# Last cross attention of a two-layer decoder: how the softmax weights are turned and multiplied with the values

## The edit

The softmax weights of four heads lie side by side in 308 of 384 columns (the rest is zero) and are turned as three full chunks of 128, so a row of a chunk is one pair of head and context position. The values are laid out to match, once per batch: a block matrix of 384 rows x 32 columns for each group of four heads, zero outside a row's own head. Now the values are the stationary operand (128 x 32), the turned weights stream over them (128 columns), and the four groups of heads write four quarters of 32 PSUM partitions; a matrix of zeros and ones (rowHead) in place of the values gives the sums, repeated for the 8 columns of a head. The result comes out with features on partitions, so the 4 transposes and the copy behind them go. There are 24 products for each tile of tokens, each of 128 streamed columns, where there were 16 of 9 columns. They wait until all four groups of a tile have been turned. The blocked values are made ahead, in the experts of batch 0, from repeated context rows that two more loads bring.

```diff
+            sp.dma_start(rowHead[:], d["rowHead"]).then_inc(ld_rot, 16)
+            sp.dma_start(ctxRows[:], d["ctxRows"]).then_inc(ld_rot, 16)
...
+                if k == 11:
+                    dve.wait_ge(x_sampled, B * H)
+                    dve.memset(prob[:], 0.0)
+                elif k in (17, 19):
+                    i = (k - 17) // 2
+                    dve.wait_ge(ld_rot, 96)
+                    dve.wait_ge(e_kv, i + 2)
+                    dve.tensor_tensor(vBlock[:, i].rearrange("p i (g k) -> p i g k", g=4),
+                                      bank[(3, 7)[i]][:, 0:RC * P].rearrange("p (i g k) -> p i g k", i=RC, g=4),
+                                      rowHead[:].unsqueeze(2).to_broadcast([P, RC, 4, 4 * HD]),
+                                      ALU.mult).then_inc(e_vb, 1)
...
+            def value_rows(b, dst):
+                for i in range(RC):
+                    ins = with_bias(dst[:, i * P:i * P + P], ctxRows[:, b, i * P:i * P + P], ew[:, 2 * D:3 * D],
+                                    row("ev", D))
+                ins.then_inc(e_kv, 1)
...
-                for k in range(4):
-                    ins = pe.transpose(bank[pb[j % len(pb)]][0:C, k * P:k * P + P], prob[:, n % 3, k, :], ident[:])
+                for k in range(RC):
+                    ins = pe.transpose(bank[pb[j % len(pb)]][:, k * P:k * P + P], prob[:, n % 3, k * P:k * P + P],
+                                       ident[:])
...
-            def values_of(b, j):
-                for k in range(4):
-                    hh = 4 * (j % 4) + k
-                    ins = mm(bank[yb[t % len(yb)]][:, (HD + 1) * hh:(HD + 1) * (hh + 1)],
-                             probT[:, n % 2, k * P:k * P + P], ve[:, b, hh, :])
+            def values_of(b, t):
+                pe.wait_ge(e_pts, b * H + 4 * t + 4)
+                pe.wait_ge(e_vb, B)
+                if t == 2:
+                    pe.wait_ge(e_ytok, 2 * b + 1)
+                for part in range(2):
+                    for i in range(RC):
+                        for g in range(4):
+                            at = 2 * P * part + P * (t % 2)
+                            w = rowHead[:, i, :] if part else vBlock[:, b, i, 4 * HD * g:4 * HD * (g + 1)]
+                            ins = pe.matmul(bank[Y_BANKS[b][0]][4 * HD * g:4 * HD * (g + 1), at:at + P], w,
+                                            probT[:, (4 * (b * NT + t) + g) % 8, i * P:i * P + P],
+                                            start=i == 0, stop=i == RC - 1, tile_position=(0, 4 * HD * g))
...
-            def normalise(b, t):
+            def normalise(b, p):
+                y = bank[Y_BANKS[b][0]]
+                dve.wait_ge(e_yh, b * NT + 2 * p + 2)
+                link(dve.reciprocal(total[:], y[:, 2 * P:4 * P]))
+                dve.tensor_tensor(yT[:, b, 2 * p * P:2 * (p + 1) * P], y[:, 0:2 * P], total[:],
+                                  ALU.mult).then_inc(e_ytok, 1)
...
-                if k == 53:
-                    pe.wait_ge(e_ytok, NT * (b + 1))
-                    turn_tiles(bank[S_BANKS[b][0]], yTok[:, b], e_yturn)
-                elif k == 55:
-                    pe.wait_ge(e_yT, b + 1)
+                if k == 55:
+                    pe.wait_ge(e_ytok, 2 * (b + 1))
```

More of the change, by code:

```diff
@@ L24 @@
 CP = C + 1
+RC = 3
 E, F = 8, 512
@@ L140, in program @@
         ew = sb("ew", [P, 4 * D])
-        ve = sb("ve", [C, B, H, HD + 1])
         peak = sb("peak", [P, 2, 4])
-        total = sb("total", [P, 2, H])
+        total = sb("total", [P, 2 * P])
         qamax = sb("qamax", [P, 3, WQ_N // QB])
@@ L195, in program @@
         wdT, at = shared(at, [P, 3, D])
+        probT_at = at
+        probT, at = shared(at, [P, 8, RC * P])
+        vBlock, at = shared(at, [P, B, RC, D])
+        rowHead, at = shared(at, [P, RC, 4 * HD])
+        ctxRows, _ = shared(probT_at, [P, B, RC * P])
         qSilu, at = shared(0, [P, S])
@@ L207, in program @@
         qe, at = shared(at, [P, S])
-        prob, at = shared(at, [P, 3, 4, C])
-        probT, at = shared(at, [C, 2, 4 * P])
+        prob, at = shared(at, [P, 3, RC * P])
         xq, at = shared(at, [P, NT, D])
@@ L275, in program @@
             "l_rstd l_z l_zturn l_zT l_y")
-        (e_lora, e_weights, e_kv, e_kve, e_kb, e_q, e_qe, e_s, e_sub, e_exp, e_pt, e_pts, e_yh, e_ytok,
-         e_yturn, e_yT, e_y) = sems("e_lora e_weights e_kv e_kve e_kb e_q e_qe e_s e_sub e_exp e_pt e_pts e_yh "
-                                    "e_ytok e_yturn e_yT e_y")
+        (e_lora, e_weights, e_kv, e_kve, e_vb, e_kb, e_q, e_qe, e_s, e_sub, e_exp, e_pt, e_pts, e_yh, e_ytok,
+         e_y) = sems("e_lora e_weights e_kv e_kve e_vb e_kb e_q e_qe e_s e_sub e_exp e_pt e_pts e_yh "
+                                    "e_ytok e_y")
         (f_wq, f_wturn, f_wT, f_xq, f_xturn, f_xT, f_gu, f_silu, f_h, f_hq, f_hturn, f_hT, f_y, f_done) = sems(
@@ L288, in row @@
             return biases[:, ROWS[name] - ROWS["xq"]:ROWS[name] - ROWS["xq"] + n]
-        PREPARE, SETTLE, READY, TAIL = 10, 29, 18, 77
+        PREPARE, SETTLE, READY, TAIL = 10, 29, 20, 77
         EARLY, LATE = 30, 29
@@ L349, in program @@
         ROTATIONS = (27, 29, 31, 33, 35, 37, 39, 41, 43)
-        READY_AT = (28, 30, 32, 34, 36, 38, 40, 42, 44, 45, 46, 47, 48, 49, 50, 51, 53, 55)
+        READY_AT = (28, 30, 32, 34, 36, 38, 40, 42, 44, 45, 46, 47, 48, 49, 50, 51, 52, 53, 54, 55)
         def beside_samples(n, prepare, settle):
@@ L510, in _ @@
             link(pool.memset(minusHalf[:], -0.5))
-            link(pool.memset(ve[:], 1.0))
             pool.memset(ones[:], 1.0).then_inc(set_ready, 1)
@@ L589, in tail @@
                 elif k == 19:
-                    pool.wait_ge(e_kve, 2)
+                    pool.wait_ge(e_kve, 1)
                     if b:
@@ L700, in ready @@
                 elif k == 17:
-                    act.wait_ge(e_kv, 3)
+                    act.wait_ge(e_kv, 1)
                     evacuate(keT[:].rearrange("p b c -> p (b c)"), bank[7][:, 0:B * C],
                              bias=we[:, E_COLS["bk"]:E_COLS["bk"] + 1]).then_inc(e_kve, 1)
-                    act.wait_ge(set_ready, 2)
-                    evacuate(ve[:, :, :, 0:HD], bank[7][0:C, 256:256 + B * D].rearrange(
-                        "p (b h e) -> p b h e", b=B, e=HD)).then_inc(e_kve, 1)
             def silu_unit(b, i):
@@ L776, in tail @@
                     norm_evac(4, b)
-                elif k == 54:
-                    act.wait_ge(e_yturn, b + 1)
-                    evacuate(yT[:, b, :], bank[S_BANKS[b][0]]).then_inc(e_yT, 1)
                 elif k in (62, 65):
@@ L789, in tail @@
                         act.wait_ge(e_sub, n + 1)
-                        act.activation(prob[:, n % 3], prob[:, n % 3], ACT.Exp).then_inc(e_exp, 1)
+                        act.activation(prob[:, n % 3, 0:4 * C], prob[:, n % 3, 0:4 * C], ACT.Exp).then_inc(e_exp, 1)
                     j = k - 34
@@ L794, in tail @@
                         act.wait_ge(e_pt, n + 1)
-                        if n >= 2:
-                            act.wait_ge(e_yh, n - 1)
-                        evacuate(probT[:, n % 2, :], bank[PT_BANKS[b][j % len(PT_BANKS[b])]][0:C, :]).then_inc(e_pts, 1)
+                        if n >= 8:
+                            act.wait_ge(e_yh, n // 4 - 1)
+                        evacuate(probT[:, n % 8, :],
+                                 bank[PT_BANKS[b][j % len(PT_BANKS[b])]][:, 0:RC * P]).then_inc(e_pts, 1)
                 if k >= 63:
@@ L1232, in tail @@
                 elif k == 14:
-                    dve.wait_ge(ld_rot, 64)
+                    dve.wait_ge(ld_rot, 96)
                     dve.wait_ge(l_state, b + 1)
@@ L1262, in tail @@
                         soften(b, k - 31)
-                    if 0 <= k - 36 < H and (k - 36) % 4 == 3:
-                        normalise(b, (k - 36) // 4)
+                    if k in (43, 51):
+                        normalise(b, (k - 43) // 8)
                 if k == 56:
@@ L1307, in soften @@
                     dve.wait_ge(e_pt, n - 2)
-                dve.tensor_tensor(prob[:, n % 3], s3, peak[:, n % 2, :].unsqueeze(2).to_broadcast([P, 4, C]),
+                dve.tensor_tensor(prob[:, n % 3, 0:4 * C].rearrange("p (h c) -> p h c", h=4), s3, peak[:, n % 2, :].unsqueeze(2).to_broadcast([P, 4, C]),
                                   ALU.subtract).then_inc(e_sub, 1)
-            def normalise(b, t):
[L1313 to L1319, removed]
+            def normalise(b, p):
[4 more added lines that the diff above has]
+                                  ALU.mult).then_inc(e_ytok, 1)
             def quantise_x(b, h, o):
@@ L1600, in ready @@
                     pe.wait_ge(e_weights, 1)
+                    pe.wait_ge(ld_rot, 96)
                     mm(bank[7][:, 0:B * C], ew[:, D:2 * D], wx[:, X_COLS["ctx"]:X_COLS["ctx"] + B * C]).then_inc(e_kv, 1)
-                    for b in range(B):
```

(28 more changed lines are left out.)

## What the kernel has to compute

```python
x = x + L1_xattn(layernorm(x), ctx_1024)          # ctx_1024: 2 x 77 x 128
def L1_xattn(x, feature, ...):                    # H = 16 heads of D = 8
    q  = lora_linear(x, Wq, ...).reshape(B, T, 16, 8).transpose(0, 2, 1, 3)
    kv = lora_linear(feature, Wf, ...)            # keys and values, 128 columns each
    ...
    att = einsum('bhtd,bhsd->bhts', q, k) / sqrt(8)
    att = where(tril(ones(512, 77)), att, -inf)
    att = softmax(att, axis=-1)
    y = einsum('bhts,bhsd->bhtd', att, v).transpose(0, 2, 1, 3).reshape(B, T, 128)
    return lora_linear(y, Wp, ...)
x = x + L1_ffn(layernorm(x))                      # fp4-quantised MLP
```

## The kernel as it stood

| what | value |
|---|---|
| time, median of 3 | 524.45 us (521.66 to 529.21) |
| profiled execution: time / span | 524.44 us / 522.6 us |
| mean granted TensorE clock | 0.741 |
| PE busy | 399.3 us (76%) |
| PE weight loads busy | 327.1 us (63%) |
| DVE busy | 301.8 us (58%) |
| ACT busy | 143.0 us (27%) |
| chain that ended last | PE 47%, DVE 28%, issue 12%, POOL 6% |

### One profiled run, no edit

One profiled execution on the slowest core, in us unless ns is written; L12 is line 12 of the kernel. 1 busy time (PEld: TensorE's weight loads), 2 busy tenths in 40 slices (PEclk: granted clock), 3 DMA queues, 4 the chain that ended last, 5 costly groups with the idle time before them and its releaser, 6 DMA issues.

```text
span 522.6 us, 9528 instructions
## 1 busy us (share of the span) xinstructions
PE 399.3 (76%) x3795; PEld 327.1 (63%) x3795; DVE 301.8 (58%) x731; ACT 143.0 (27%) x287; POOL 95.0 (18%) x95
## 2 busy tenths in 40 slices
PE   6987966586566887895799993699786377998265
PEld 3656866576525787873779882586585245697135
DVE  6478899979873479512423442632213986552685
ACT  1221232232131242330233231222830112353031
POOL 5141022406073024005001205000001100000000
PEclk8887555555569889899799998556657575898575
DMA  8708354432065169419146701000000000000000
GB/s 248 225 8 220 121 175 149 146 122 97 3 230 180 66 227 305 138 50 348 61 161 223 251 26 41 0 1 0 0 2 0 1 0 17 5 1 1 1 0 20
DMA packets 25911, 50.56 MB, mean 97 GB/s; under 512 B 3226, under 2 KB 17786, under 8 KB 25868
## 3 DMA queue, kind: packets, MB, share of 16 engines
q1 hardware_dynamic: 24844, 47.87, 28.7%
q0 software_dynamic: 1024, 2.10, 1.2%
HBM read 44.29 MB, written 5.67 MB: 96 GB/s over the span
## 4 chain that ended last, share of the span: by engine, by line
PE 47%; DVE 28%; issue 12%; POOL 6%; DMA 3%; ACT 3%; SPq 1%; POOLq 0%; DVEq 0%; ACTq 0%
PE psum L1379 40%; PE psum L1787 4%; DMA xSlot<-xD 2%; DVE shared L1023 2%; DVE scratch L1034 2%; DVE stats L859 2%; DVE scratch L1032 1%; POOL xD L566 1%; DVE xn L871 1%; POOL rstd L504 1%; POOL yGot L578 1%; POOL shared L557 1%; DVE qamax L904 1%; DVE hidden L1178 1%; DVE scratch L919 1%
## 5 line engine op out<-in xcount | busy, mean ns | idle before, releaser
L1379 PE MATMUL psum<-shared 78*128 78x32 bf16 (+2 forms) x2142 | 113.6, 209 | 44.3 <-DVE shared L1023 29.1
L1379 PEld LDWEIGHTS psum<-shared 78*128 78x128 bf16 (+1 forms) x2142 | 92.4, 118 | 51.4 <-issue 32.9
L1379 PE MATMUL psum<-xgT,wR 128*128 128x128 f32 x480 | 65.7, 294 | 2.2 <-ACT xgT L611 1.6
L1379 PEld LDWEIGHTS psum<-xgT,wR 128*128 128x128 f32 x480 | 62.6, 210 | 3.1 <-issue 2.1
L1178 DVE TENSOR_TENSOR hidden<-gSilu,psum 128x512 f32<-128x512 f32 x37 | 25.4, 686 | 66.3 <-PE psum L1379 64.7
L611 ACT ACTIVATE shared<-psum 77x512 f32<-77x512 f32 (+3 forms) x68 | 28.5, 448 | 64.5 <-PE psum L1379 43.5
L1379 PEld LDWEIGHTS psum<-ve,shared 77*128 77x128 f32 x256 | 41.9, 249 | 0.0
L1379 PE MATMUL psum<-ve,shared 77*128 77x9 f32 x256 | 40.4, 288 | 0.0
L503 POOL TENSOR_SCALAR varEps<-moments 128x4 f32<-128x4 f32 x14 | 3.8, 271 | 198.6 <-DVE moments L862 198.6
L659 ACT COPY shared<-psum 128x320 f32<-128x320 f32 x32 | 23.1, 724 | 54.2 <-DVE scratch L1032 54.2
L1379 PE MATMUL psum<-wR,hidden 128*128 128x128 f32 x240 | 32.6, 279 | 3.6 <-DVE hidden L1178 2.6
(11 more groups left out here) (235 smaller groups left out, 589.5 us busy)
## 6 DMA issues: line engine op xcount, KB each, us to landing
wR<-in_wE SPq DMA_DIRECT2D x30, 768.0 KB, 4.4
shared<-placesD SPq DMA_DIRECT2D x32, 400.0 KB, 3.7
xD<-ySlot SPq DMA_DIRECT2D x2, 960.0 KB, 9.2
yD<-ySlot SPq DMA_DIRECT2D x30, 64.0 KB, 4.0
xSlot<-xD SPq DMA_DIRECT2D x6, 256.0 KB, 4.2
wS<-in_wS SPq DMA_DIRECT2D x1, 768.0 KB
x<-in_x SPq DMA_DIRECT2D x2, 256.0 KB, 3.1
out<-x SPq DMA_DIRECT2D x8, 64.0 KB, 1.6
```

The source lines that it names most:

```text
L1379: return pe.matmul(o, lhsT, rhs, start=start, stop=stop)
```

## Timing with the edit

Run time went down by 7.3%.

The changed kernel takes 488.24 us (median; 483.55 to 489.47) against 524.63 us before: a ratio of 0.927, 95% interval 0.921 to 0.933. The profiled execution's span is 486.5 us (522.6 us before), with a mean granted TensorE clock of 0.786 (0.741).

The account below looks back on a forecast made before the run. TensorE was taken to set the pace in the units; savings of 4 us (batch 1), 8 us (batch 0) and 2 us (end), less 1 to 2 us of preparation, gave about 13 us less: 511 us, between 497 and 527 us.

Parts of the forecast that it names:

- The step on overlap: Value products on TensorE: column quarters partly overlap, so about 2.6 us of values, a tile of 6.4 us, batch 1 4 us less.
- The branch that the prediction set beside it: All four quarters overlapped: values about 1.3 us a tile, VectorE and ScalarE the limit, some 27 us less, near 497 us.
- The step that failed: Batch 0's units: at half the clock they save twice batch 1's 4 us, so 8 us.
- a risk that it might stay low in batch 1: Smaller risk: streams come in bursts, TensorE waits between them, and its clock stays low in batch 1; no size given.
- The term for the end of batch 1: End of batch 1: without the turn and its copy some 2 us more fall away.
- The cost of preparing the values: Expert stage: preparing the blocked values and the larger loads cost 1 to 2 us.
- VectorE and ScalarE as the next limit: Units: the two need about 1 us a unit and become the limit if all four quarters overlap, near 497 us.

## Afterwards

### Why the kernel became faster, and where the prediction fell short

**The main cause.** The 36 us come from the two stretches in which the units run: batch 0's (from the experts' sums of batch 1 to batch 0's residual sum) took 48.5 us instead of 73.9 us, batch 1's (from its queries to its residual sum) 30.9 us instead of 41.5 us. Two effects make them up. The first is overlap: four products run at once in four column quarters of TensorE. That is worth 10.4 us in batch 1 and 6.2 us in batch 0, as the changed kernel with its products ordered quarter by quarter shows: there, 48 value instructions take 4.14 us instead of 1.45 us, and the stretches of the two batches take 41.2 and 54.7 us. The second effect is the other 19 us, all in batch 0, and is for the larger part the clock. The kernel ordered quarter by quarter does as much TensorE work per tile at the full clock as the kernel before: four units of 0.85 us and 4.14 us of values are 7.5 us, against 7.4 us. In batch 1, at the full clock for most of the stretch, the two take 41.2 and 41.5 us. Yet batch 0 takes 54.7 us instead of 73.9 us, with a mean granted clock of 0.90 instead of 0.61 over the stretch (0.85 in the changed kernel). And with the kernel before left as it was, but for filler work that raised the clock ahead of batch 0's units, that stretch took 63.5 us, 10.4 us less, although the clock fell back half-way.

A smaller part of the 19 us may be shorter waits for ScalarE: with the old products at the full clock a unit of batch 0 took 2.26 us and one of batch 1 1.85 us, so by an estimate about 0.4 us a unit, some 6 us for 16 units, was there to be saved beside the clock. How much of it was saved is not separated. Batch 1 had a little help from the clock too: the kernel before began its units at 0.50 and spent 3.24 us on the first three products for the scores, where the kernel ordered quarter by quarter, at 1.00, spent 1.66 us.

**What moved the clock.** Before, every unit carried eight value instructions that stream 9 columns behind a load of 128, and TensorE worked through 25 us of batch 0's units without a gap at 0.50. Three things are shown.

The early rise came with the order. In the changed kernel the clock rose at about 336.6 us, 3 us after the first unit and before the first new value product (339.22 us): since its long wait TensorE had run only scores and transposes. With the old products held back in the same way, and nothing else changed but the buffers for it, the clock rose as early (335.6 us, 3 us after the first unit).

Holding the clock came with the new products (three full transposes a unit instead of four are part of that change). In the changed kernel it stayed at 1.00 through three runs of 48 value instructions, until TensorE had waited 2.6 us for ScalarE. With the old 9-column products in runs it fell during or right after several of them, in batch 1 twice while TensorE had not been idle at all. In single units, a clock already at 1.00 stayed there with the old products too (batch 1 before).

Longer streams alone also raise it. With the old order of the units, and the old products made to stream 144 columns (every head writes the same columns, so the attention result is one head's alone), the clock rose within 6 us and the kernel took 0.972 of the time before (0.965 to 0.979).

This is not a full rule of the clock. In the kernel before, products of 384 columns from 374.27 to 378.63 us left it at 0.50, and with the 144-column products it stayed at 0.50 for 10 us after a stall, although TensorE was busy throughout. How the 19 us split between the early rise and the quicker return after stalls was not measured separately.

**The step on overlap** expected that two quarters at a time would run together: 2.6 us of values a tile, and 4 us less in batch 1. It was mis-sized: 1.45 us was measured, 2.9 times faster than in a row, and batch 1's stretch lost 10.7 us. (The prediction's terms for a tile add up to 6.3 us, where it wrote 6.4 us; nothing hangs on that.) The branch that the prediction set beside it (all four quarters, about 1.3 us) was the right one, but its total, 497 us, was still 9 us too high. The Trainium skill (TensorE: Matmul & The Clock Gate, Part 3: Packing small matmuls) gives 2.38 times for three column tiles. The trace agrees with that order, with 2.9 times for four.

**The step that failed** is the one on batch 0. It took the half clock as given and doubled batch 1's saving: 8 us, where 25.4 us was measured. With the true overlap that way of counting gives 2 times 10.7, or 21 us, which is near the measured 25.4 us for the wrong reason: putting the products in a row costs only 6.2 us there, and 19 us stay. (TensorE also waits for ScalarE in that stretch, and its mean clock was 0.85 with overlap and 0.90 without, so 6.2 us is not overlap alone.) The prediction treated the clock as a property of the stage, and considered it only as a risk that it might stay low in batch 1. The changed instructions and their order moved it, from a mean of 0.61 to 0.85 over batch 0's stretch.

**The term for the end of batch 1** (2 us less without the turn and its copy) came out near zero. Before, 2.44 us passed from the end of the value products (479.17) to the projection (481.61); after, 2.33 us (444.73 to 447.06). The turn of 1.0 us, the copy of 0.6 us and the small reciprocal of 0.26 us went, and a reciprocal of 1.76 us came: it works on 256 columns instead of 16, since each sum stands eight times over and two tiles are divided at once.

**The cost of preparing the values** was put at 1 to 2 us. In the expert stage the last product of batch 0's experts is followed by batch 1's shared experts at 234.40 us instead of 231.20 us, so it is up to 3.2 us; the whole stretch up to the routed sums differs by 2.5 us. That stretch also varied by itself: it took from 322.2 to 332.4 us in the six kernels' profiles, so the term can't be told more closely.

**VectorE and ScalarE as the next limit**, which the prediction expected if all four quarters overlapped, was right in part. In batch 0, ScalarE loads a table in 1.28 us each time it changes between the exponential and the SiLU of the linear attention, six times within 14 us, and the weight loads of TensorE's transposes wait for ScalarE for up to 2.9 us there. In batch 1 TensorE still sets the pace at first: four units of 0.85 us and 1.45 us of values are 4.85 of the 5.04 us from one tile to the next. VectorE's reduction and subtraction (0.47 and 0.48 us, a unit every 0.90 us) nearly keep up with it. Behind the reciprocal of 1.76 us for the first two tiles they come late: TensorE waits 1.46 us, and the next tile takes 6.16 us (434.09 to 440.25 us).

**What the prediction had no term for:** 2.6 us less between the two attention stretches. The trace shows where they lie: just before batch 1's queries the same 22 matmul instructions took 5.60 us at a mean clock of 0.88, where they took 8.13 us at 0.50 before. That the change brings this is not shown, for the changed kernel with its products ordered quarter by quarter took 8.13 us there as well.

### What to carry to other kernels

Read the granted clock of the stage that the change touches, and ask whether the changed instructions, or their new order, will move it: here a TensorE that was never idle stood at half the clock for 25 us, and left it when its products came in another order or streamed longer. With products of few output columns (32 here), four column quarters paid off only when neighbours in the stream went to different quarters, so put the loop over quarters innermost. When sums are repeated to keep a layout simple, count the reciprocal at its full width.

### What the runs showed of the hardware

- f32 products of 128 x 32 weights and 128 columns in four column quarters: 1.45 us for 48 instructions in rotation, 4.14 us quarter by quarter. The weight loads, 0.11 us each, overlap as well: 48 of them span 1.25 us in rotation.
- With 144 columns streamed instead of 9, eight value instructions took 0.98 us instead of 0.81 us at the full clock (454.31 to 455.29 us in the kernel with longer streams): with a load of 128 columns for each, 16 times the columns cost 0.17 us.
- A TensorE that was never idle went from a clock of 1.00 in one window of 6 us (440 to 446 us) to a mean of 0.69 in the next, most of whose first 4 us were a run of 9-column products (445.60 to 449.89 us).
- A TensorE that was never idle also stayed at 0.50 for 25 us (332 to 357 us, units with 9-column products) and for 10 us (378.45 to 388.9 us, with 144-column products for more than half of it).
- VectorE's reciprocal from PSUM: 0.26 us for 128 x 16, 1.76 us for 128 x 256, about 6.3 ns for each further column.
